# A graph layer on one core: fifty node tiles finished inside the edge loop

**Profiler page.** One profiled execution on the slowest core, in us unless ns is written; L12 is line 12 of the kernel. 1 busy time (PEld: TensorE's weight loads), 2 busy tenths in 40 slices (PEclk: granted clock), 3 DMA queues, 4 the chain that ended last, 5 costly groups with the idle time before them and its releaser, 6 DMA issues. The chain is left out here.

```text
span 2380.7 us, 54340 instructions
## 1 busy us (share of the span) xinstructions
PE 2248.4 (94%) x18531; PEld 2183.2 (92%) x18531; DVE 2017.1 (85%) x2585; ACT 1882.1 (79%) x2526; POOL 1658.6 (70%) x1726
## 2 busy tenths in 40 slices
PE   5899299999999999999999999999999999999998
PEld 4789199999999999999999999999999999999987
DVE  8898588888888888888888888888888888888877
ACT  7776488888888888888888888888888888888765
POOL 6733477777777777777777777777777777777612
PEclk9999699999999999999999999999999999999999
DMA  9345955544455555445544554455544545555466
GB/s 309 99 145 152 277 132 132 131 132 131 132 131 132 132 131 132 131 131 131 131 131 132 131 132 131 132 131 132 131 130 130 132 131 132 131 132 131 110 222 214
DMA packets 257465, 341.15 MB, mean 143 GB/s; under 512 B 34325, under 2 KB 203891, under 8 KB 257423
## 3 DMA queue, kind: packets, MB, share of 16 engines
q0 software_dynamic: 78624, 218.57, 34.7%
q1 hardware_dynamic: 173215, 116.80, 16.9%
q10 hardware_dynamic: 5584, 5.24, 0.8%
HBM read 299.93 MB, written 40.55 MB: 143 GB/s over the span
## 5 line engine op out<-in xcount | busy, mean ns | idle before, releaser
L904 POOL DMA_INDIRECT hrow<-h_tab,idx x1563 | 1481.7, 948 | 482.4 <-issue 475.5
L1006 PE MATMUL ps_rel<-table,one 128*128 128x258 f32 x12504 | 1609.7, 285 | 57.6 <-ACT one L957 27.9
L1006 PEld LDWEIGHTS ps_rel<-table,one 128*128 128x128 f32 x12504 | 1544.3, 190 | 79.2 <-issue 75.3
L1091 DVE TENSOR_TENSOR ps_rel<-ps_rel,hrow 128x771 f32<-128x771 f32 x521 | 503.2, 966 | 244.9 <-DMA hrow<-h_tab,idx 158.2
L942 ACT CAST high<-ps_rel 128x771 fp32r<-128x771 f32 x521 | 419.3, 805 | 339.4 <-DVE ps_rel L1091 337.3
L949 ACT ACTIVATE one<-typ_b,rel_id 128x768 fp32r<-128x768 f16 x783 | 676.2, 930 | 2.9 <-DMA typ_b<-typ_row 2.9
L957 ACT ACTIVATE one<-one 128x2304 fp32r<-128x2304 f32 x261 | 556.7, 2133 | 0.0
L1095 DVE TENSOR_TENSOR low<-ps_rel,high 128x771 fp32r<-128x771 f32 x521 | 501.0, 962 | 29.9 <-ACT high L942 2.7
L1025 PE MATMUL ps_sum<-high,member 128*128 128x258 f32 x1563 | 397.9, 283 | 2.4 <-DVE acc L1109 2.4
L1025 PE MATMUL ps_sum<-low,member 128*128 128x258 f32 x1563 | 396.7, 282 | 0.0
L1025 PEld LDWEIGHTS ps_sum<-high,member 128*128 128x128 f32 x1563 | 297.0, 190 | 2.6 <-issue 2.6
(11 more groups left out here) (127 smaller groups left out, 917.4 us busy)
## 6 DMA issues: line engine op xcount, KB each, us to landing
typ_b<-typ_row SPq DMA_DIRECT2D x261, 192.0 KB
hrow<-h_tab,idx POOLq DMA_INDIRECT x1563
base_out<-work SPq DMA_DIRECT2D x49, 256.0 KB, 2.2
work<-in_x SPq DMA_DIRECT2D x48, 256.0 KB, 3.0
acc<-in_x SPq DMA_DIRECT2D x6, 1792.0 KB, 15.4
h_tab<-acc SPq DMA_DIRECT2D x10, 899.5 KB, 11.6
row<-base_out SPq DMA_DIRECT2D x14, 512.0 KB, 4.1
out<-done_row POOLq DMA_DIRECT2D x14, 512.0 KB, 4.8
```

The lines of the kernel that those rows point to most:

```text
L904: nc.gpsimd.indirect_dma_start(rows, None, dram[table], bass.IndirectOffsetOnAxis(ap=index, axis=0)).then_inc(landed, 16)
L1006: mm = nc.tensor.matmul(ps_rel[q % 2][:, c, 0:z.DM], one[:, g, k, col:col + P], t["table"][:, k, a, :], start=(k == 0 and a == 0), stop=(k ...
L1091: nc.vector.tensor_tensor(product, product, hrow[:, odd, places(q), :], ALU.mult).then_inc(msg_ready[q], 1)
```

**Old kernel.**

| | before |
|---|---|
| median of the timed runs | 2377.84 us |
| the profiled execution: its time, its span | 2382.44 us, 2380.7 us |
| PE, DVE, ACT, POOL busy in 1200 to 2200 us (edge loop) | 979.97, 857.26, 826.13, 756.78 us |
| gathers in these 1000 us, and busy time of one (L904) | 799, 0.95 us |
| tail, 2260 to 2381 us: PE, DVE, ACT busy | 111.27, 88.91, 68.25 us |
| product of the tail (L1299): first and last start | 2266.3 and 2374.0 us |
| final pass of VectorE for one tile (L1329) | 0.484 us |
| load of the square root's table at the tail's start (L1273) | 1.28 us |

**Reference program.**

```python
h = jnp.maximum(_layernorm(x, axis=-1), 0.0)
...
h_src = h_hc[src]
r_uv = r_hc[edge_type]
m = clifford_linear(h_src * r_uv, msg_w, msg_b)
gate = jax.nn.sigmoid(r_uv.reshape(r_uv.shape[0], -1) @ gate_w.T + gate_b)
m = m * gate[:, :, None]
...
norm = jnp.maximum(deg_src[src] * deg_dst[dst], 1.0) ** (-0.5)
m = m * norm[:, None, None]
h_agg = jax.ops.segment_sum(m, dst, num_segments=num_nodes)
h_out = clifford_linear(h_hc + h_agg, upd_w, upd_b)
...
x = x + h_out.reshape(num_nodes, -1)
```

**Change tried.** Tile `c`, 0 to 49, is finished in the loop during steps 28+2c and 29+2c. In the even step ScalarE copies the tile out of `acc` ahead of its first split, TensorE turns it at the third quarter, ScalarE takes the root of the degree and copies the turned tile ahead of its third split, and VectorE does three one-column operations and the bias part; in the odd step TensorE multiplies ahead of its first quarter and VectorE finishes the tile in place. The queue of SyncE loads the row of `base_out` over the tile and stores the result. The turned tile and the product lie in unused columns of `ps_rel[0]`. The weight stays in SBUF and the bias row in PSUM from the preparation on, and the preparation tests that each of the fifty tiles is complete when its turn comes; otherwise a general path runs. The tail does the other 48 tiles in bodies of 12 instead of 14.

```diff
+        self.HALF = (self.STEPS - 2) // 2
+        self.FOLD = 50
+        self.J0 = self.HALF - self.FOLD
...
+                nc.scalar.activation(logit[:, 0:1], t["eps"][:, :], ACT.Sqrt)
...
+                pe.wait_ge(deg_ready, 1)
+                nc.tensor.matmul(ps_pair[:, P:P + D], ones[0:1, :], w_ext[:, :], start=True, stop=True).then_inc(w_rows_ready, 1)
...
-        ps_window = ctx.enter_context(nc.psum_tensor("ps_window", [P, 512], F32))
+        ps_window = t["ps_kept"]
+        ps_tile = ps_rel[0][:, 0:2, z.DM:z.DM + P]
+        tile_norm = sb("tile_norm", [P, 3], F32)
+        a_tile = sb("a_tile_in_loop", [P, 2, P], F32)
...
 
             for n in range(2):
-                step(n, n, n // 2)
-            with eng.Fori(1, HALF) as j:
+                step(n, n, n // 2, None)
+            with eng.Fori(1, z.J0) as j:
                 for n in range(2):
-                    step(2 * j + n, n, j)
-            for n in range(2 * HALF, z.STEPS):
-                step(n, n % 2, n // 2)
+                    step(2 * j + n, n, j, None)
+            with eng.Fori(z.J0, z.HALF) as j:
+                for n in range(2):
+                    step(2 * j + n, n, j, j - z.J0)
+            for n in range(2 * z.HALF, z.STEPS):
+                step(n, n % 2, n // 2, None)
...
+                def load_row(c):
+                    sp.wait_ge(tile_staged, c + 1)
+                    hold(sp, passed[1])
+                    sp.dma_start(node_tile(c), dram["base_out"][ds(c * P, P), :]).then_inc(tile_row_in, 16)
+
+                def store_tile(c):
+                    sp.wait_ge(tile_done, c + 1)
+                    hold(sp, passed[1])
+                    sp.dma_start(out[ds(c * P, P), :], node_tile(c)).then_inc(tile_out, 16)
...
+                def stage_tile(c):
+                    at_least(act, tile_product, c)
+                    nc.scalar.copy(a_tile[:, :, :].rearrange("p a l -> p (a l)"), node_tile(c)).then_inc(tile_staged, 1)
+
+                def copy_tile(c):
+                    act.wait_ge(tile_turned, c + 1)
+                    nc.scalar.copy(a_tile[:, :, :], ps_tile).then_inc(tile_copied, 1)
+
+                def root_tile(c):
+                    act.wait_ge(tile_chain, 4 * c + 1)
+                    nc.scalar.activation(tile_norm[:, 0:1], tile_norm[:, 0:1], ACT.Sqrt).then_inc(tile_root, 1)
...
+                        if c is not None:
+                            copy_tile(c)
                         nc.scalar.copy(high[:, places(q), 0:z.DX], ps_rel[q % 2][:, :, 0:z.DX]).then_inc(high_ready[q], 1)
...
+                        if c is not None and not odd:
+                            for half in range(2):
+                                act.wait_ge(added[half], 2 * i - 2)
+                            stage_tile(c)
                         split(i, 0)
...
+                        if c is not None and not odd:
+                            root_tile(c)
                         if exists(i + 1):
                             distances(i + 1, 0)
...
+                            split(i, 2, None if odd else c)
...
+                def turn_tile(c):
+                    pe.wait_ge(tile_staged, c + 1)
+                    for a in range(2):
+                        mm = nc.tensor.transpose(ps_tile[:, a, :], a_tile[:, a, :], t["ident"][:, :])
+                    mm.then_inc(tile_turned, 1)
+
+                def multiply_tile(c):
+                    pe.wait_ge(tile_copied, c + 1)
+                    for f in range(2):
+                        for a in range(2):
+                            mm = nc.tensor.matmul(ps_tile[:, f, :], a_tile[:, a, :], t["w_agg"][:, a, f * P:f * P + P], start=(a == 0), stop=(a == 1))
+                    mm.then_inc(tile_product, 1)
...
+                        if c is not None and q == 2:
+                            turn_tile(c)
+                        if c is not None and q == 0:
+                            multiply_tile(c)
...
+                                relate(i, q, c if q == (0 if odd else 2) else None)
...
+                def clamp_tile(c):
+                    nc.vector.tensor_scalar(tile_norm[:, 0:1], t["acc"][:, ds(c, 1), D + 1], 1.0, None, ALU.max).then_inc(tile_chain, 1)
+
+                def inverse_tile(c):
+                    dve.wait_ge(tile_root, c + 1)
+                    nc.vector.reciprocal(tile_norm[:, 1:2], tile_norm[:, 0:1]).then_inc(tile_chain, 1)
+
+                def bias_tile(c):
+                    dve.wait_ge(tile_chain, 4 * c + 2)
+                    nc.vector.tensor_tensor(tile_norm[:, 2:3], t["acc"][:, ds(c, 1), D], tile_norm[:, 1:2], ALU.mult).then_inc(tile_chain, 1)
+
+                def part_tile(c):
+                    dve.wait_ge(tile_chain, 4 * c + 3)
+                    dve.wait_ge(tile_row_in, 16 * c + 16)
+                    nc.vector.scalar_tensor_tensor(out=node_tile(c), in0=ps_window[:, P:P + D], scalar=tile_norm[:, 2:3],
+                                                   in1=node_tile(c), op0=ALU.mult, op1=ALU.add).then_inc(tile_chain, 1)
+
+                def finish_tile(c):
+                    dve.wait_ge(tile_product, c + 1)
+                    dve.wait_ge(tile_chain, 4 * c + 4)
+                    node = node_tile(c).rearrange("p (a l) -> p a l", a=2)
+                    nc.vector.scalar_tensor_tensor(out=node, in0=ps_tile, scalar=tile_norm[:, 1:2], in1=node,
+                                                   op0=ALU.mult, op1=ALU.add).then_inc(tile_done, 1)
 
                 def fast():
...
+                        if c is not None:
+                            finish_tile(c)
                         nc.vector.tensor_tensor(low[:, places(q), 0:z.DX], ps_rel[q % 2][:, :, 0:z.DX],
...
+                            if c is not None and not odd:
+                                if q == 0:
+                                    clamp_tile(c)
+                                elif q == 1:
+                                    inverse_tile(c)
+                                elif q == 2:
+                                    bias_tile(c)
+                                else:
+                                    part_tile(c)
...
-        TILES = 14
-        TURN_BUFS = 7
-        LOTS = [(0, 4), (4, 7), (7, 11), (11, TILES)]
+        TILES = 12
+        TURN_BUFS = 6
+        LOTS = [(0, 4), (4, 8), (8, TILES)]
         AHEAD = 2
-        L = z.NT // TILES - 1
-        norm = sb("in_norm", [P, z.NT], F32)
-        b_norm = sb("b_norm", [P, z.NT], F32)
-        one_row = sb("one_row", [1, P], F32)
-        w_ext = sb("w_ext_rows", [P, D], F32)
+        LEFT = z.NT - z.FOLD
+        L = LEFT // TILES - 1
+        norm = sb("in_norm", [P, LEFT], F32)
+        b_norm = sb("b_norm", [P, LEFT], F32)
+        w_ext = t["ps_kept"][:, P:P + D]
+        w_agg = t["w_agg"]
         a_row = sb("a_row", [P, TURN_BUFS, D], F32)
         a_tile = sb("a_tile", [P, TURN_BUFS, D], F32)
-        w_agg = sb("w_agg_back", [P, 2, D], F32)
         row = sb("row", [P, TILES, D], F32)
         done_row = sb("done_row", [P, TILES, D], F32)
         ps_turn = [ctx.enter_context(nc.psum_tensor(f"ps_a_turn{n}", [P, 512], F32))[:, 0:D] for n in range(2)]
         ps = [ctx.enter_context(nc.psum_tensor(f"ps_final{n}", [P, 512], F32))[:, 0:D] for n in range(2)]
-        ps_w = ctx.enter_context(nc.psum_tensor("ps_w_ext", [P, 512], F32))
```

More of the change, by code:

```diff
@@ L77, in __init__ @@
         self.FLAT = self.NT * COUNT
+        self.HALF = (self.STEPS - 2) // 2
+        self.FOLD = 50
+        self.J0 = self.HALF - self.FOLD
         assert self.NT % 14 == 0 and self.NP <= 16000 and r <= 2048
         assert self.FLAT * P >= e and self.STEPS > 4 and 0 < self.FULL < P and self.KT > 1
+        assert self.J0 > 1 and n < self.NP - 1 and (self.NT - self.FOLD) % 12 == 0
 def prepare(nc, z, io, dram, t):
@@ L130, in prepare @@
         bad = sb("bad", [P, 1], F32)
+        w_ext = sb("w_ext", [1, D], F32)
+        done_by = sb("done_by", [P, -(-z.NG // 4) * 4], F32)
         upd_w = sb("upd_w", [P, C, BL], F32)
@@ L203, in prepare @@
         bias_ready = sem("bias_ready")
+        w_rows_ready = sem("w_rows_ready")
         rel_zero = sem("rel_zeroed")
@@ L334, in _ @@
                     sp.wait_ge(hs_out[n], 16 * (b - a))
-                sp.wait_ge(stored, 96)
+                sp.wait_ge(stored, 80)
             @block.scalar
@@ L386, in _ @@
                 nc.scalar.copy(flat(w_agg[:, :, :]), ps_w[:, :]).then_inc(w_ready, 1)
-                nc.scalar.copy(t["w_ext"][:, :], ps_b[0:1, 0:D]).then_inc(w_ready, 1)
+                nc.scalar.copy(w_ext[:, :], ps_b[0:1, 0:D]).then_inc(w_ready, 1)
                 def mean(n):
@@ L747, in _ @@
                 far = late[:, 0:z.CH]
-                digit = late[:, z.CH:z.CH + z.CH // 2].bitcast(I16)
+                early = late[:, z.CH:z.CH + z.NG]
+                digit = late[:, z.CH + z.NG:z.CH + z.NG + z.CH // 2].bitcast(I16)
                 wide = late_hi[:, 0:z.CH]
@@ L753, in _ @@
                 dve.wait_ge(first_ps, 1)
```

(114 more changed lines are left out.)

45 lines of the change are left out of this document (15 added, 30 removed).

**Forecast.** GpSimd's gathers were taken to pace the edge loop, TensorE just behind. 2377.8 less 57 us of tail plus 33 of loop and preparation gave 2354, named as 2350 us, range 2324 to 2374; faster 0.84.

**After the run.** The edit saved 1.2% of the run time.

The changed kernel takes 2348.3 us (median of 4 runs, 2347.81 to 2349.36) where the kernel before takes 2377.85 us in the same comparison: a ratio of 0.9876, with a 95% interval of 0.9859 to 0.9893, so 29.5 us or 1.2% less; the interval lies wholly below 1, and the gain is clear of the noise. The profiled execution has a span of 2346.7 us against 2380.7.

What follows compares the result with a forecast made beforehand.

Steps and rivals of the forecast that it cites:

- The pace before: Edge loop before: GpSimd's gathers without a gap, twelve in 15.02 us, set the pace; TensorE just behind, four quarters 14.45 us.
- The tail, 55 us: 50 of the tail's 98 tiles go away, at 1.10 us of products each: 55 us less.
- Start of the tail, 2 us: At the tail's start the table load, the weight's return from DRAM and the bias row's copy go: about 2 us less.
- The preparation, 1 us: Ahead of the edge loop, the preparation gains about 1 us of new work.
- The pair, 30.7 us: Two loop steps with one folded tile: 28.9 + 1.2 + 0.6 = 30.7 us against 30.04, 0.6 to 0.7 lost.
- old TensorE work: TensorE's existing quarters in a pair of steps, at 3.61 us each: 28.9 us per pair.
- new work: TensorE's added work per folded tile in the loop, in pieces of 128 columns: counted as 1.2 us per pair.
- ScalarE's copies: In the even step, two 0.4 us copies ahead of activations TensorE's quarters wait for: some 0.3 us delay at each place.
- free time: TensorE's spare time in two loop steps under the gathers' pace: about 1.1 us, which its added work would just fit.
- The sum: Whole kernel: 2377.8 - 57 + 33 = 2354 us; the 33 is about 32 for fifty pairs and about 1 for preparation.
- reserve: Whole kernel: a little more of the free time may be used, so 2350 us was named instead of 2354.

**Why the prediction was right, and where some of its terms were not.**

The forecast was 2350 us, the time is 2348.3 us. The main cause of the gain is that 50 of 98 tiles left a tail in which TensorE needed 1.10 us for each (55.0 us less from the first to the last product of the tail), while inside the edge loop the same work cost 0.49 to 0.50 us per tile, because TensorE had time to spare there under the pace of GpSimd's gathers.

- **The pace before.** The forecast said that the gathers set the loop's pace and TensorE is just behind. This held: with three quarters of the tile's products left out, a pair of steps took 30.078 us, the 30.04 of 24 gathers within 0.04, though TensorE had less to do. In the changed kernel itself TensorE sets the pace of the folded pairs.
- **The tail, 55 us.** Measured 55.0.
- **Start of the tail, 2 us.** Measured 2.2 us, and 0.8 at its end. The root's table load of 1.28 us no longer stands at the tail's start; it has moved into the preparation (at 280.9 us). None stands in the loop, though square roots now alternate with copies and absolute values. The Trainium skill, "ScalarE: Activation LUTs", section "Table sets: the hidden batching unit", says that cheap functions such as copy, relu and abs are in every set of tables; the trace agrees, with four table loads in the whole execution before and four after, none of them in the loop. With two tiles folded instead of fifty, those two and all that is not the folding were worth 2.8 us.
- **The preparation, 1 us.** The loop's first product starts 1.2 us later, at 303.2 us. In six other traces with the same preparation it started at 303.2 to 310.4 us, so this figure is smaller than the spread.
- **The pair, 30.7 us: measured 30.545, with terms that were off in both directions.** The forecast added 28.9 us of old TensorE work, 1.2 us of new work and two delays of 0.3 us by ScalarE's copies. With the products put ahead of the wait, TensorE's weight loads were busy for 997.55 of 1000 us and a pair took 30.229 us on the chip where the change took 30.539; this is TensorE's work alone. The new work in it is 0.18 us for the transposes (1215.52 to 1215.70 in the changed kernel) and 0.81 for the products (1195.79 to 1196.60 in the first trace with the products ahead), 0.99 us and not 1.2. That leaves 29.24 us of old work, not 28.9, and 0.80 us of free time under the gathers' 30.04, not 1.1: the forecast had taken 3.61 us for every quarter, and some take 3.70 (1207.36 to 1211.06 before the change). The delays come to 0.31 us, not 0.6. 29.24 + 0.99 + 0.31 gives the 30.54, and the forecast came within 0.2 us of it because a term that was too small stood beside two that were too large.
- **ScalarE's copies.** That they delay TensorE by way of the one-hot activation was right at one of the two places: with the copy of the turned tile cut to 16 columns the kernel took 2338.05 us beside 2349.51. At the other place, the first copy of the tile ahead of the even step's first split, the forecast's 0.3 us did not come: the activation behind it ends at 1213.18 + 2.13 = 1215.31, before TensorE has done the products ahead of it (the last starts at 1215.40, and TensorE goes on 0.12 us later).
- **The sum.** The forecast had 32 us for the fifty pairs, and they cost 24.3; with small differences in the other steps the loop grew by 22.8 us. Its terms gave a gain of 24 us, and the profiled spans differ by 34.0. Two things brought the named time close all the same, and neither was foreseen: 4 us were taken off the sum as a reserve, and the medians differ by 29.5 us only, as the profiled execution of before took 2382.44 us, 4.6 above its median. Where in that execution the 4.6 us lie is open. The terms were near; that the total is within 2 us is in part luck.

Of TensorE's load the busy share of matmuls alone tells little, since their modelled ends overlap. From 1200 to 2200 us it went from 979.97 us before to 996.42 with the change and 999.99 with the products ahead; weight loads went from 968.00 to 988.17 and 997.53. With the short copy the matmuls read 1000.00 and the weight loads 995.05, though a pair lasted 0.1 us longer than with the products ahead. The Trainium skill, "Perfetto Trace Analysis", section "Identifying the Most-Contended Engine", advises to judge TensorE by its share of peak arithmetic and by the busy share of weight loads instead of that of matmuls. For the weight loads the trace agrees: they fall short of 1000 by 32.0 us before, 11.8 with the change, 5.0 with the short copy and 2.5 with the products ahead, in the order of the pairs' lengths within the three folded kernels, where the matmuls show 3.6, 0.0 and 0.0.

**What to carry to other kernels.**

Work moved out of a tail into a loop costs only what it takes beyond the free time of the engine it loads, so first find which engine sets the pace and how much the others have to spare per step; here 0.99 us of TensorE work, put ahead of the wait, cost 0.19 us. A new instruction should stand ahead of every wait that it doesn't need: the same products behind the wait for the one-hot matrices cost 0.31 us more per pair, 15.5 us in all. On an engine with idle time a small copy can still cost its full length, when it stands ahead of the operation whose end another engine waits for.

**What the runs showed of the hardware that was not expected.**

- A wait of TensorE that ScalarE's activation ended is booked as "issue" in the profile (15.5 us in 51 waits ahead of the folded products). When the products moved ahead of that wait it was gone, and when the copy in front of the activation was made 0.20 us shorter, 0.9 us in 2 waits were left. "Issue" is not proof of a cost of the engine's own.
- The same kernel took 2377.85, 2379.82 and 2386.46 us as the median on three occasions, up to 0.36% apart, while the ratio of change to before was 0.9876 and 0.9875 on the two of them on which the changed kernel ran.
- A change to single-precision products of 128 columns and back, in the middle of the loop, costs little beyond them: with the products ahead of the wait they take 0.81 us (1195.79 to 1196.60). The quarter behind the tile's transposes or products takes 3.70 or 3.71 us in that kernel, where the next one takes 3.61 or 3.62; but a quarter with nothing put ahead of it can take 3.70 as well (1207.36 to 1211.06 before the change), so whether the 0.09 us belong to the change of kind is not shown.
